# Splitting the shared expert's weights on GpSimd ahead of its scatters instead of on ScalarE and VectorE between the batches

### What does this kernel compute?

```python
H = x @ W.T + adapter_delta                      # 16 batches of 256 tokens, D = 512
scores = softmax(H @ gate_w.T); top 6 of 64      # routing
y = routed experts (silu(g) * u) @ w_down        # 64 experts, F = 352
shared = silu(H @ sh_gate.T) * (H @ sh_up.T) @ sh_down.T   # FS = 704
return x + y + shared
```

### What does the change do?

The eight pieces become seven: four of the gate and up weights (128 x 1408, 704 KB) and three of the down weights (128 x 1024, 512 KB). There are two buffers instead of one. GpSimd issues the loads itself, on its own DMA queue, and makes both the high part and the low part of each piece, all before its first scatter. ScalarE, VectorE and SyncE no longer have any of this work; TensorE's wait for the last low part stays where it was.

```diff
--- before.py
+++ after.py
@@ -20,8 +20,6 @@
 CH = WROW // NCH
 NLD = 4
 LD = WROW // NLD
-NSH = 8
-SHP = 2 * WROW // NSH
 GU0, DN0 = 0, KD * 2 * F
 GRP = 512
 NG = TOK // GRP
@@ -37,7 +35,7 @@
 NF = 2
 
 
-def moe_kernel(nc, xT, xn, WT, AT, BT, scal, idx, gwT, cst, pad, shw, wE, out):
+def moe_kernel(nc, xT, xn, WT, AT, BT, scal, idx, gwT, cst, pad, shg, shd, wE, out):
     f32, f32r, bf16, i32, u32 = (mybir.dt.float32, mybir.dt.float32r, mybir.dt.bfloat16,
                                  mybir.dt.int32, mybir.dt.uint32)
     ALU, ACT, AX = mybir.AluOpType, mybir.ActivationFunctionType, mybir.AxisListType
@@ -116,7 +114,7 @@
             wt_raw = sb(ctx, "wt_raw", [P, KD, D])
 
 
-            sh_raw = w_raw[:, 0:SHP]
+            sh_raw = w_raw[:, 0:4 * FS].rearrange("p (a n) -> p a n", a=2)
             o = 4 * FS
             at_raw = w_raw[:, o:o + D].rearrange("p (k n) -> p k n", k=KD)
             bt_raw = w_raw[:, o + D:o + 2 * D]
@@ -223,7 +221,6 @@
             tab_ready, tab_stored, tab_loaded = sem("tab_ready"), sem("tab_stored"), sem("tab_loaded")
             slot_loaded, slotT_done, idxT_ready = sem("slot_loaded"), sem("slotT_done"), sem("idxT_ready")
             sh_hi, sh_lo, picked = sem("sh_hi"), sem("sh_lo"), sem("picked")
-            shh, shl = (t[:].rearrange("p (n c) -> p n c", c=SHP) for t in (wh, wl))
             htr_loaded, hth_ready, htl_ready = sem("htr_loaded"), sem("hth_ready"), sem("htl_ready")
             sgu_done, ssilu_done, sm_ready, smh_ready, sml_ready = (sem("sgu_done"), sem("ssilu_done"), sem("sm_ready"),
                                                                     sem("smh_ready"), sem("sml_ready"))
@@ -234,18 +231,22 @@
 
             HALF = FSC[5][1]
 
-
-            def over_batches(eng, slot, piece=lambda n: None):
+            shared_pieces = []
+            for k in range(KD):
+                shared_pieces.append((shgh[:, k, :], shgl[:, k, :], sh_raw[:, k % 2, :], shg[:, k * 2 * FS:(k + 1) * 2 * FS]))
+            for n, (f, m) in enumerate(((0, 2), (2, 2), (4, 2))):
+                shared_pieces.append((shdh[:, f:f + m, :].rearrange("p f d -> p (f d)"),
+                                      shdl[:, f:f + m, :].rearrange("p f d -> p (f d)"),
+                                      sh_raw[:, n % 2, 0:m * D], shd[:, f:f + m, :].rearrange("p f d -> p (f d)")))
+
+            def over_batches(eng, slot):
 
                 slot(0, 0, True, 2)
                 with eng.Fori(0, BATCH // 2 - 2) as i:
                     slot(2 * i + 1, 1, False, 2)
-                    piece(i)
                     slot(2 * i + 2, 0, False, 2)
                 slot(BATCH - 3, 1, False, 2)
-                piece(BATCH // 2 - 2)
                 slot(BATCH - 2, 0, False, 1)
-                piece(BATCH // 2 - 1)
                 slot(BATCH - 1, 1, False, 0)
 
             def over_groups(eng, group):
@@ -292,23 +293,11 @@
                         sp.wait_ge(x_loaded, 16 * b)
                         sp.dma_start(xraw[par][:], xT[b]).then_inc(x_loaded, 16)
 
-                    def load_shared(n, first=False):
-
-                        if not first:
-                            sp.wait_ge(sh_lo, n)
-                        sp.dma_start(sh_raw, shw[n]).then_inc(shared_loaded, 16)
-
-                    def pair_of_batches(i, first=False):
+                    with sp.Fori(0, BATCH // 2 - 1) as i:
                         load(2 * i + 2, 0)
                         store(2 * i, 0, i)
-                        load_shared(i, first)
                         load(2 * i + 3, 1)
                         store(2 * i + 1, 1, i)
-
-                    pair_of_batches(0, True)
-                    with sp.Fori(1, BATCH // 2 - 1) as i:
-                        pair_of_batches(i)
-                    load_shared(NSH - 1)
 
                     sp.wait_ge(ht_stored, 16 * (BATCH - 2))
                     sp.dma_start(ht_raw[:], HT_d[0]).then_inc(htr_loaded, 16)
@@ -369,6 +358,24 @@
 
                 @block.gpsimd
                 def _(pool):
+                    def load_shared(n):
+                        _, _, dst, src = shared_pieces[n]
+                        pool.dma_start(dst, src).then_inc(shared_loaded, 16)
+
+
+                    pool.wait_ge(cst_ready, 1)
+                    load_shared(0)
+                    for n, (hi, lo, piece, _) in enumerate(shared_pieces):
+
+                        pool.wait_ge(shared_loaded, 16 * (n + 1))
+                        if n + 1 < len(shared_pieces):
+                            if n >= 1:
+                                pool.wait_ge(sh_lo, n)
+                            load_shared(n + 1)
+                        pool.tensor_copy(hi, piece).then_inc(sh_hi, 1)
+                        pool.wait_ge(sh_hi, n + 1)
+                        pool.tensor_tensor(lo, piece, hi, ALU.subtract).then_inc(sh_lo, 1)
+
                     pool.wait_ge(slot_padded, 16 * (NCOL // P))
 
                     def scatter(b, par, turn):
@@ -484,11 +491,7 @@
                         else:
                             columns_hi(n + 1, False)
 
-                    def shared_hi(n):
-                        act.wait_ge(shared_loaded, (n + 1) * 16)
-                        act.copy(shh[:, n, :], sh_raw).then_inc(sh_hi, 1)
-
-                    over_batches(act, slot, shared_hi)
+                    over_batches(act, slot)
 
                     act.wait_ge(h_stored, 16 * BATCH)
                     over_groups(act, group)
@@ -602,11 +605,7 @@
                         route(b, par, base, left)
                         assert st.n == (NROUTE if first else NST)
 
-                    def shared_lo(n):
-                        dve.wait_ge(sh_hi, n + 1)
-                        dve.tensor_tensor(shl[:, n, :], sh_raw, shh[:, n, :], ALU.subtract).then_inc(sh_lo, 1)
-
-                    over_batches(dve, slot, shared_lo)
+                    over_batches(dve, slot)
 
                     def combine(n, i, first):
 
@@ -845,7 +844,7 @@
 
                     over_batches(pe, slot)
 
-                    pe.wait_ge(sh_lo, NSH)
+                    pe.wait_ge(sh_lo, len(shared_pieces))
                     over_groups(pe, group)
 
 
@@ -1150,8 +1149,6 @@
     wdn[:, :F] = L0_ffn_w_down.transpose(0, 2, 1)
     wdn = wdn.reshape(E, 3, P, D).transpose(0, 2, 1, 3).reshape(E, P, 3 * D)
     dn = L0_ffn_sh_down.T
-    shg = chunks(np.concatenate([L0_ffn_sh_gate[:FS5], L0_ffn_sh_up[:FS5], L0_ffn_sh_gate[FS5:], L0_ffn_sh_up[FS5:]], 0)).reshape(P, -1)
-    shd = np.concatenate([dn, dn[FS5:]], 0).reshape(6, P, D).transpose(1, 0, 2).reshape(P, -1)
     arrays = {
         "xT": x.transpose(0, 2, 1).reshape(BATCH, KD, P, SEQ).transpose(0, 2, 1, 3),
         "xn": x.reshape(TOK, D),
@@ -1163,7 +1160,8 @@
         "gwT": chunks(L0_ffn_gate_w),
         "cst": cst,
         "pad": np.broadcast_to(np.stack([np.arange(TOK, TOK + P), np.zeros(P)], 1).astype(np.float32).reshape(1, 2 * P), (P, 2 * P)),
-        "shw": np.concatenate([shg, shd], 1).reshape(P, NSH, SHP).transpose(1, 0, 2),
+        "shg": chunks(np.concatenate([L0_ffn_sh_gate[:FS5], L0_ffn_sh_up[:FS5], L0_ffn_sh_gate[FS5:], L0_ffn_sh_up[FS5:]], 0)).reshape(P, -1),
+        "shd": np.concatenate([dn, dn[FS5:]], 0).reshape(6, P, D).transpose(1, 0, 2),
         "wE": np.concatenate([wgu, wdn], 2),
     }
     arrays = {f"{k}_dram": np.ascontiguousarray(v) for k, v in arrays.items()}
```

### Where does the old version spend its time?

How to read it: one execution, slowest core, us unless ns; L and a number is a source line. 1 busy time by engine, 2 the same in 40 slices (tenths; PEclk the granted TensorE clock), 3 DMA queues, 4 the chain that set the end, 5 groups by cost and what they waited for, 6 DMA issues and landing times.

```text
span 2226.0 us, 49979 instructions
## 1 busy us (share of the span) xinstructions
PE 2123.0 (95%) x11667; PEld 1870.0 (84%) x11668; DVE 1182.8 (53%) x2336; ACT 821.1 (37%) x1709; POOL 1065.4 (48%) x1131
## 2 busy tenths in 40 slices
PE   8998999999999999999999999999999999999996
PEld 7877777777788888888888888888988888888886
DVE  6887422322345555555555555555555555555553
ACT  4443111211233443444343433444443444443442
POOL 2777750000045555555555555455555555554554
PEclk9998999999999999999999999999999999999998
DMA  5544121122467666667666666666666776766754
GB/s 195 161 139 148 40 76 57 57 73 74 142 139 172 166 156 154 159 167 177 157 154 169 168 145 153 160 162 162 169 162 165 185 164 158 169 161 156 180 134 67
DMA packets 122823, 320.01 MB, mean 144 GB/s; under 512 B 20529, under 2 KB 29489, under 8 KB 121586
## 3 DMA queue, kind: packets, MB, share of 16 engines
q1 hardware_dynamic: 66114, 201.28, 29.8%
q0 software_dynamic: 56688, 118.46, 27.4%
HBM read 234.54 MB, written 85.66 MB: 144 GB/s over the span
## 4 chain that ended last, share of the span: by engine, by line
PE 49%; DMA 17%; issue 4%; POOL 1%; POOLq 1%; DVE 0%; DVEq 0%; ACT 0%
DMA xg<-H_rows,idxc 14%; PE o_ps L109 5%; PE o_ps L110 5%; PE o_ps L111 5%; PE xt_ps L1069 5%; PE g_ps L109 5%; PE u_ps L109 4%; PE u_ps L111 4%; PE g_ps L110 4%; PE g_ps L111 4%; PE u_ps L110 4%; DMA out_dram<-eo,idxd 2%; PE ht_ps L1096 2%; POOL idxc L908 1%; POOLq L870 1%
## 5 line engine op out<-in xcount | busy, mean ns | idle before, releaser
L938 POOL DMA_INDIRECT out_dram<-eo,idxd x224 | 530.2, 2367 | 474.9 <-DVE eo L1025 236.3
L1025 DVE TENSOR_SCALAR eo<-o_ps,wT 128x512 f32 (+1 forms) x223 | 167.5, 751 | 418.4 <-DMA out_dram<-eo,idxd 227.7
L1031 DVE TENSOR_TENSOR wl<-w_raw,wh x512 | 343.0, 713 | 4.4 <-ACT wh L983 4.3
L911 POOL DMA_INDIRECT xg<-H_rows,idxc x224 | 228.3, 1019 | 197.7 <-POOL idxc L908 197.7
L109 PE MATMUL g_ps<-wh,xgh 128*128 128x352 f32 x892 | 310.0, 348 | 8.1 <-issue 5.7
L983 ACT CAST wh<-w_raw x512 | 302.6, 645 | 7.2 <-DMA w_raw<-wE_dram 5.3
L111 PE MATMUL u_ps<-wh,xgl 128*128 128x352 f32 x892 | 290.7, 326 | 0.0
L109 PE MATMUL u_ps<-wh,xgh 128*128 128x352 f32 x892 | 289.7, 325 | 0.0
L111 PE MATMUL g_ps<-wh,xgl 128*128 128x352 f32 x892 | 289.2, 324 | 0.0
L110 PE MATMUL g_ps<-wl,xgh 128*128 128x352 f32 x892 | 288.5, 323 | 0.0
L109 PE MATMUL o_ps<-wh,hh 128*128 128x512 f32 (+1 forms) x669 | 286.1, 428 | 1.8 <-DVE hl L1044 1.8
(11 more groups left out here) (208 smaller groups left out, 3846.2 us busy)
## 6 DMA issues: line engine op xcount, KB each, us to landing
w_raw<-wE_dram SPq DMA_DIRECT2D x256, 544.0 KB
xraw<-xT_dram SPq DMA_DIRECT2D x16, 512.0 KB
H_rows<-H_s SPq DMA_DIRECT2D x16, 512.0 KB
H_cols<-HT_s SPq DMA_DIRECT2D x16, 512.0 KB, 3.5
wt_raw<-H_cols SPq DMA_DIRECT2D x8, 1024.0 KB
xraw<-xn_dram SPq DMA_DIRECT2D x32, 256.0 KB
out_dram<-xraw SPq DMA_DIRECT2D x32, 256.0 KB, 2.0
w_raw<-shw_dram SPq DMA_DIRECT2D x8, 544.0 KB, 5.5
```

The source lines that it names most:

```text
L911: pool.indirect_dma_start(out=xg[:], out_offset=None, in_=H_d, in_offset=bass.IndirectOffsetOnAxis(ap=idxc[:], axis=0)).then_inc(xg_loaded ...
L938: pool.indirect_dma_start(out=out, out_offset=bass.IndirectOffsetOnAxis(ap=idxd[par][:], axis=0), in_=eo[:, par * D:(par + 1) * D], in_off ...
L1025: dve.tensor_scalar(eo[:, bass.ds((g & 1) * D, D)], o_ps[:], wT[:, bass.ds(col, 1)], None, ALU.mult).then_inc(eo_ready, 1)
L1031: dve.tensor_tensor(wl16[:, q % (2 * NCH), :], raw16[:, q % (2 * NCH), :], wh16[:, q % (2 * NCH), :], ALU.subtract).then_inc(wl_ready, 1)
```

### How long did it take before?

| | |
|---|---|
| median of 3 (lowest, highest) | 2226.31 us (2220.52, 2227.74) |
| profiled execution | 2227.74 us, span 2226.0 us |
| mean granted TensorE clock | 0.988 |
| TensorE busy | 2123.0 us, 95% |
| VectorE / ScalarE / GpSimd busy | 53% / 37% / 48% |
| batches, groups, experts | to about 212 us, to about 610 us, the rest |

### What was expected?

TensorE, busy 58.4 of 60 us in the batches, was taken as the bound. Gains of 2 + 2.7 + 1.3 us less 1 us of cost made 5 us, so 2221.5 us, range 2215 to 2229 us.

### Faster or slower?

Slower: a run takes 0.63% more time than it did.

The changed kernel takes 2239.64 us (median of 9, 2231.21 to 2245.56), against 2226.31 us: ratio 1.0063, 95% interval 1.0044 to 1.0082, 13.3 us slower between the medians, about 14 by the ratio. The profiled execution took 2243.63 us, its span 2241.7 us.

A forecast was written before the change was run, and what follows sets the result against it.

The forecast's parts named there:

- the last term of the sum: First 70 us: GpSimd working beside VectorE and the shared loads packed there cost perhaps 1 us.
- VectorE freed of the subtractions: In the batches: eight VectorE subtractions (10.3 us) go, TensorE's weight loads wait 6.8 us for acc; 2 us won.
- ScalarE's share: In the batches: removing eight ScalarE copies buys nothing, as ScalarE is busy only 25.7 of 60 us.
- The switch to the groups: Last shared load, queued on SyncE ahead of the H_rows store, goes; most of TensorE's 2.84 us stall goes, 2.7 us.
- The clock loss behind it: Behind the switch stall, clock 0.64 over 200 to 212 us: some 2.5 us lost, half expected back, 1.3 us.
- the won terms: The gains in the sum: 2 us in the batches, 2.7 us of stall and 1.3 us of clock at the switch.
- The later scatters: GpSimd's scatters end some 40 us later, at about 360 us; first loaded in the last group, so no cost.
- The rival: First batches: GpSimd slows VectorE by a fifth for some 50 us, switch stall stays; 2233 us; chance of slower 0.09.

### Why was the prediction wrong?

**The main cause.** GpSimd's subtractions block VectorE, and TensorE waits for VectorE. The step that failed is the last term of the sum: the prediction gave GpSimd working beside VectorE, together with the packed loads, a cost of perhaps 1 us, with no row behind it. It was 17.9 us in batches 2 and 3 (counted from 0), which took 42.0 us instead of 24.1. In the changed kernel's trace each of the seven subtractions (2.4 to 3.2 us) catches one VectorE operation, often of a dozen elements for each partition, and holds it until the subtraction is over. The longest lengthening is 2.85 us, and over the seven they come to 2.4 + 2.7 + 2.75 + 2.85 + 1.9 + 0.5 + 2.0 = 15.1 us; three more operations caught by casts add 2.0 us. VectorE was busy 51.3 of 60 us before, so there was little room. Its chain ends in acc, the count per expert that TensorE needs, and TensorE waited 6.5 and 5.3 us for it. With the loads still on GpSimd's queue and no split on GpSimd at all the groups began at 205.4 us and the kernel took 2218.9 us, so the packed loads are not the cause. With the subtractions alone left out and the high parts still made on GpSimd the groups began at 207.9 instead of 221.6 us and the kernel took 2223.3 us; with each subtraction made twice TensorE waited 27.0 instead of 11.8 us for acc and the kernel took 2251.3 us.

The GpSimd groups of the changed kernel (us busy, mean ns):

```profile
L377 POOL TENSOR_TENSOR wl<-w_raw,wh 128x1408 fp32r<-128x1408 f32 x4 | 12.7, 3180 | 0.3
...
L375 POOL CAST wh<-w_raw 128x1408 fp32r<-128x1408 f32 x4 | 5.6, 1394 | 0.0
```

A subtraction of 1408 columns takes 3.18 us where a cast of as many takes 1.39; VectorE had taken 1.29 us for 1088. So the work also runs 1.9 times as long per column on the engine that it was moved to (2.26 against 1.19 ns). The Trainium skill, GPSIMD Engine Reference, section "Engine selection", calls GpSimd about 2 times slower for elementwise operations of two inputs and roughly line-rate for one; the trace agrees with the first at 1.9 times. The cast's 0.99 ns for a column is in keeping with the second, though no VectorE cast of that size stands beside it.

The Trainium skill, SBUF — State Buffer, section "Who interferes with whom", says that a VectorE instruction with two SBUF inputs contends with a GpSimd instruction that reads SBUF, that copies and scalar operations in a two-port mode contend as well, and that the second to issue blocks until the first ends; reductions on trn2 don't. By that rule, the trace agrees: 0.17 us became 2.89 us and ended within 0.05 us of the subtraction's end, while the reduction of 128 x 768 elements, in the kernel with each subtraction cut into quarters, took 1.46 us, half of it beside a running quarter, against 1.5 us before.

**The second part of the price was the clock.** The prediction counted the clock at the switch to the groups, and not in the batches. TensorE stood still for 6.5 and 5.3 us, and behind each wait its granted clock was at the lower of its two levels, 1.2 GHz. Its stretches in the changed kernel, behind the first wait and behind the second:

```profile
37.50:46.50 9.00, 8.93 (x39) 8.36 (x40) 7.54 (x11) 1.83 (x3) 7.98 (x6) 0.50 0.54 177
...
59.00:65.00 6.00, 6.00 (x35) 5.92 (x36) 3.97 (x12) 1.82 (x3) 4.48 (x6) 0.61 0.04 3
```

In the first, 8.93 us of work at 0.50 are 4.5 us lost; in the last, 6.0 us at 0.61 are 2.3 us lost. Waits of 11.8 us and a clock loss of 6.8 make 18.6 us, against 17.9 measured. With the same splits spread out, one behind the scatters of each of the first seven batches, the kernel took 2256.4 us, 17 more than packed. TensorE's waits for acc came to 15.7 us there and the clock loss to 15.8, since behind three waits of 2.7 to 3.6 us it ran some 9 us at the lower clock.

**VectorE freed of the subtractions: the right sign, and too small.** The prediction counted 2 us for it. The eleven batches behind the splits (4 to 14) take 11.89 instead of 12.28 us each, 4.2 us won. That ScalarE's share buys nothing is borne out: with no split on GpSimd and fourteen copies on ScalarE between the batches the same eleven took 130.5 us, against 130.8. With the subtractions back on VectorE they took 132.5, against 135.1 before, so about 1.6 of the 4.2 us hang on who subtracts; what won the other 2.6 no run separates.

**The switch to the groups: right.** The last shared load, queued ahead of H_rows (the store of H by rows), was said to cause most of TensorE's 2.84 us stall. The stall is gone, and the interval is 3.0 us shorter (2.7 predicted). It is gone as well in the kernel where ScalarE has copies between the batches and in the one where VectorE has the subtractions back; what both share with the changed kernel is that the loads are on GpSimd's queue. The size is in part luck: it came from a rate of some 200 GB/s for which no row was shown, and in the profile before these loads took a median of 5.5 us from issue to landing. The clock loss behind it was said to come half back, 1.3 us (the loss was put at 2.5 us as a third of 6.68, which is 2.2). TensorE's wait for wtl, the low part of the first group's H, grew from 2.48 to 3.89 us, the matmul behind it still took 0.76 us, and 0.9 us came back. Together the won terms are 8.1 us where 6 were predicted, and 17.9 less 8.1 is the 9.8 us by which the groups begin later (221.6 instead of 211.8 us).

**The later scatters: free, as predicted.** GpSimd's scatters, said to end some 40 us later at about 360 us, end at 335 instead of 318; their table is loaded at 565 us, and the groups take as long as before (378.8 against 378.5 us).

**The rival.** The prediction's other side had the mechanism, VectorE slowed by GpSimd, and 2233 us; it had a chance of 0.09. It thought of a share of a fifth. What was there is a block for a whole instruction, which counts not by GpSimd's busy share but by what VectorE has to issue at that moment. It also expected the stall at the switch to stay, which it didn't. So its 2233 us is nearer to the 2239.6 measured than the forecast was, but not by its own sum.

**What stays open.** Of the 14 us by which the kernel is slower, 9.8 come before the groups. The other 4 are not placed. The profiled pair differs by 6.5 us in the experts, whose instructions are the same. In the eight traces of this study that stage took 1609.6 to 1620.1 us; with each subtraction made twice it took 1609.6, so the blocking does not lengthen it as such. The executions of the changed kernel alone lie 14 us apart (2231.2 to 2245.6), and each stage was read from one execution of each kernel. With the subtractions back on VectorE the groups began 4.8 us earlier than before, the experts took 1617.8 us in that trace, and the kernel was not faster (2230.7 us, ratio 1.0012, 0.9994 to 1.0030). Whether the experts' stage depends on how the batches went, or only varies from one execution to the next, no run here tells.

### What carries over to other kernels?

Before work is moved to GpSimd because it has idle time, look at what VectorE does at that moment: a GpSimd instruction that streams two SBUF operands holds up even VectorE's smallest operations until it is over, so the price here was up to the length of each such instruction, and its casts held VectorE up as well. It can be free only where VectorE has slack or isn't on the path (here it was idle 9 of 60 us, and that was not enough). Where TensorE is fed by that chain, add the slower clock behind each wait. Here two waits of 3.6 us were each followed by 9 us at half clock, and seven splits spread over the batches cost 17 us more than the same seven packed, so spreading a disturbance can cost more than packing it.

### What did the runs show of the hardware?

Unexpected was how small an operation is caught: one of 128 x 2 elements took 2.89 us instead of 0.17. Not lengthened beside GpSimd's subtractions were the reduction of 128 x 768 (1.46 us), the MAX8 (0.23 us) and the index search (0.22 us). Cutting a GpSimd subtraction into quarters shortened the single lengthening to between 0.3 and 0.8 us, but more operations were caught, by quarters and by casts. The quarters of 352 columns took 1131 ns on average, where a quarter of the whole would be 795, so GpSimd was held up too, and 1.4 us came back. How long TensorE's clock stayed low did not follow the length of the wait: behind waits of 13.4, 10.8 and 2.9 us, with each subtraction made twice, it lost 5.1 us in all, and behind three of 2.7 to 3.6 us, with the splits spread, some 14.
